# A streaming residual convolution on one core: every tenth row transfer is split into 120 and 8 rows

## The edit

Six loads (halves 10, 20, ..., 60) and six stores (halves 5, 15, ..., 55) are issued as two transfers each, one of the first 120 rows and one of the last 8. Both parts count up the same semaphore, and the values waited for are counted from the parts. Everything else stays.

```diff
--- before.py
+++ after.py
@@ -166,7 +166,8 @@
 
 
         def loads(h):
-            return 16 * (h // SLOTS + (h % SLOTS >= HALVES))
+            first = h % SLOTS if h % SLOTS >= HALVES else h % SLOTS + SLOTS
+            return 16 * sum(len(load_parts(g)) for g in range(first, h + 1, SLOTS))
 
         def here(eng, h, first, last):
 
@@ -186,20 +187,30 @@
         def c_banks(h, g):
             return ab_ps if h == STEPS - 1 and g == 1 else c_ps
 
+
+        def load_parts(h):
+            return [(0, 120), (120, P)] if h >= SLOTS and h % 10 == 0 else [(0, P)]
+
+        def store_parts(h):
+            return [(0, 120), (120, P)] if h % 10 == 5 and h + 1 < STEPS else [(0, P)]
+
         def stored(h):
-            return 16 * (h // SLOTS + 1)
+            return 16 * sum(len(store_parts(g)) for g in range(h % SLOTS, h + 1, SLOTS))
 
         block = ctx.enter_context(nc.Block())
 
         @block.sync
         def _(sp):
             def load(h):
-                wait(sp, x_stored[h % SLOTS], stored(h) - 16)
-                sp.dma_start(half(h), dram(x_d, h)).then_inc(x_loaded[h % SLOTS], 16)
+                if h >= SLOTS:
+                    sp.wait_ge(x_stored[h % SLOTS], stored(h - SLOTS))
+                for a, b in load_parts(h):
+                    sp.dma_start(half(h)[a:b], dram(x_d, h)[a:b]).then_inc(x_loaded[h % SLOTS], 16)
 
             def store(h):
                 sp.wait_ge(c_added, GROUPS * (h + 1))
-                sp.dma_start(dram(out_d, h), half(h)).then_inc(x_stored[h % SLOTS], 16)
+                for a, b in store_parts(h):
+                    sp.dma_start(dram(out_d, h)[a:b], half(h)[a:b]).then_inc(x_stored[h % SLOTS], 16)
 
             def store_group(h, g):
                 sp.wait_ge(c_added, GROUPS * h + g + 1)
```

## What the kernel has to compute

```python
def reference(x, w1, b1, wk, bk, b_adap, w_fuse, b_fuse):
    v = group_norm(x, 32 groups)                      # x: (32, 128, 96, 96) f32
    f = relu(conv1x1(v, w1, b1))                      # 128 -> 32 channels
    pooled = v.reshape(N, C, 3, 32, 3, 32).max(axis=(3, 5))
    g = relu(conv1x1(pooled, w1, b1))                 # (N, 32, 3, 3)
    W = wk[None, None, :, None, None] * g[:, :, None] + bk[None, None, :, None, None]
    y = conv3x3(f, W, padding=1, one filter bank per image) + b_adap
    return x + conv1x1(y, w_fuse, b_fuse)             # 32 -> 128 channels
```

## Where the time went without the edit

| what | value |
|---|---|
| time, median of 3 | 762.54 us (762.27 to 763.0) |
| the profiled execution's own time | 769.53 us |
| its span | 767.7 us |
| transfers | 303.61 MB, 21,192 packets, mean 395 GB/s |
| busy share: DVE, ACT, POOL, PE | 89%, 75%, 76%, 78% |
| stores of 2,304 KB | 63, median 12.4 us from issue to landing |
| loads of 2,304 KB | 62, median 17.0 us from issue to landing |

### Its profile

One profiled execution on the slowest core, in us unless ns is written; L12 is line 12 of the kernel. 1 busy time (PEld: TensorE's weight loads), 2 busy tenths in 40 slices (PEclk: granted clock), 3 DMA queues, 4 the chain that ended last, 5 costly groups with the idle time before them and its releaser, 6 DMA issues.

```text
span 767.7 us, 15952 instructions
## 1 busy us (share of the span) xinstructions
PE 601.1 (78%) x6546; PEld 283.9 (37%) x6546; DVE 683.1 (89%) x580; ACT 578.1 (75%) x704; POOL 581.2 (76%) x548
## 2 busy tenths in 40 slices
PE   0688887888788788788878878788888778887882
PEld 0233433434343343343433434343333334343341
DVE  6669998999799899897999989899998989997964
ACT  5788886888588688686887878688787868886730
POOL 5788887888688878786978878788787877886600
PEclk9989998999899899998999999899999989998997
DMA  9957999999999999999999999999999999999457
GB/s 367 430 250 299 428 422 425 392 421 419 411 401 426 422 413 414 408 416 420 393 422 424 418 425 409 423 391 416 430 420 429 413 426 389 416 418 410 209 245 310
DMA packets 21192, 303.61 MB, mean 395 GB/s; under 512 B 2368, under 2 KB 4224, under 8 KB 5120
## 3 DMA queue, kind: packets, MB, share of 16 engines
q1 hardware_dynamic: 20448, 302.00, 94.6%
q10 hardware_dynamic: 672, 0.59, 0.2%
HBM read 151.59 MB, written 150.99 MB: 394 GB/s over the span
## 4 chain that ended last, share of the span: by engine, by line
DMA 45%; DVE 29%; PE 16%; issue 5%; ACT 1%; POOL 0%; DVEq 0%; SPq 0%; POOLq 0%
DMA x_sb<-x_in 27%; DVE x_sb L434 18%; DMA x_out<-x_sb 18%; DVE strip_max L396 10%; PE ab_ps L496 8%; PE c_ps L537 5%; PE c_ps L544 1%; PE c_ps L561 1%; PE c_ps L550 1%; DVE tapsel L422 1%; ACT squares L323 1%; DVE fbias L417 0%; ACT sums L332 0%; DVE tapw L427 0%; PE ab_ps L495 0%
## 5 line engine op out<-in xcount | busy, mean ns | idle before, releaser
L434 DVE SCALAR_TENSOR_TENSOR x_sb<-c_ps,zbias,x_sb 128x1536 f32<-128x1536 f32 x191 | 344.3, 1802 | 7.6 <-PE c_ps L537 7.6
L396 DVE TENSOR_REDUCE strip_max<-x_sb 128x3 f32<-128x1536 f32 x192 | 333.0, 1737 | 1.4 <-DMA x_sb<-x_in 1.2
L248 POOL TENSOR_TENSOR sums<-sums,x_sb 128x1152 f32<-128x1152 f32 x120 | 316.5, 2637 | 7.1
L323 ACT ACTIVATE squares<-x_sb,ref 128x2304 bf16<-128x2304 f32 x128 | 282.5, 2207 | 6.5 <-DMA x_sb<-x_in 4.2
L537 PE MATMUL c_ps<-fields,tapw 32*128 32x384 f32 x1528 | 190.8, 548 | 49.5 <-DVE x_sb L434 47.0
L248 POOL TENSOR_TENSOR sums<-x_sb 128x1152 f32<-128x1152 f32 x60 | 158.8, 2647 | 47.4 <-DMA x_sb<-x_in 47.3
L341 ACT ACTIVATE f_sb<-ab_ps,fbias 128x480 f32<-128x480 f32 (+1 forms) x192 | 121.3, 635 | 94.8 <-PE ab_ps L496 89.9
L496 PE MATMUL ab_ps<-x_sb,w_fold 128*32 128x480 f32 (+2 forms) x1536 | 181.2, 603 | 2.9 <-ACT fields L352 2.9
L514 PE MATMUL ab_ps<-f_sb,stw 128*32 128x294 f32 x1536 | 108.3, 414 | 0.8 <-ACT f_sb L341 0.8
L537 PEld LDWEIGHTS c_ps<-fields,tapw 32*128 32x128 f32 x1528 | 68.7, 188 | 108.8 <-DVE x_sb L434 107.4
L525 PE MATMUL ab_ps<-s_sb,const_sb 32*128 32x288 f32 x1536 | 104.6, 400 | 0.7 <-ACT s_sb L347 0.7
(11 more groups left out here) (48 smaller groups left out, 281.5 us busy)
## 6 DMA issues: line engine op xcount, KB each, us to landing
x_out<-x_sb SPq DMA_DIRECT2D x63, 2304.0 KB, 12.4
x_sb<-x_in SPq DMA_DIRECT2D x62, 2304.0 KB, 17.0
x_sb<-x_in SPq DMA_DIRECT2D x6, 768.0 KB, 8.9
x_out<-x_sb SPq DMA_DIRECT2D x3, 768.0 KB, 6.7
const_sb<-const_in ACTq DMA_DIRECT2D x1, 353.5 KB, 10.5
const_sb<-const_in ACTq DMA_DIRECT2D x1, 128.0 KB, 5.0
w_sb<-w_in ACTq DMA_DIRECT2D x1, 64.0 KB, 8.5
vec_sb<-vec_in ACTq DMA_DIRECT2D x1, 2.5 KB, 6.6
```

The costliest lines, as they stand in the source:

```text
L248: nc.gpsimd.tensor_tensor(to, quarter(h, 0) if j == 1 else to, quarter(h, j), ALU.add).then_inc(summed, 1)
L323: nc.scalar.activation(squares[:], half(h)[:, j * QPIX:(j + 1) * QPIX], ACT.Square, bias=ref[:, m % NX:m % NX + 1], scale=-1.0, accum_out= ...
L396: nc.vector.tensor_reduce(strip_max[:, p, :], blocks, AX.XY, ALU.max).then_inc(maxed, 1)
L434: nc.vector.scalar_tensor_tensor(part, c_banks(h, g)[:, :, 0:GPIX], zbias[:], part, ALU.add, ALU.add).then_inc(c_added, 1)
```

## Timing with the edit

The kernel now needs 6.5% more time.

| | median | ratio to before |
|---|---|---|
| before | 762.77 us (762.27 to 767.12) | |
| changed | 813.18 us (808.75 to 815.59) | 1.0645, 95% interval 1.0598 to 1.0692 |

That is 0.0645 x 762.77 = 49 us, or 4.1 us for each of the 12 transfers that were split.

What follows compares the result with a forecast made beforehand. The prediction took the transfers to bound the kernel from about 100 to 700 us. It summed 762.5 + 8.5 (extra rows on eight engines) - about 2 (slack) = 769.0 us, 8 in 10 between 763.0 and 771.5.

Steps and rivals of the forecast that it cites:

- What bounds the kernel: From about 100 to 700 us the transfers bound the kernel, with 16 engines 1.00 busy at 415 GB/s.
- No cost of the second issue: In the queue, 12 added issues bring no bytes and can hide in waits of 495.9 us.
- How the rows are dealt: In each split transfer, 120 rows go as 8 on each of 15 engines, the last 8 as one on each of 8.
- the price of a row: On each of 16 busy engines, a row of 18,432 bytes takes 0.71 us at 415 GB/s.
- the extra row of the eight engines: Over the 12 split transfers, the same eight engines carry 12 more rows, 8.5 us in all.
- The slack and the sum: In the drain from 710 to about 714 us, up to 3.7 us may be absorbed; about 2 us was taken off.
- The forecast of slower: Whole kernel slower by over 0.2%: chance 0.80, forecast 769.0 us.
- The other side: If the relieved engine holds back every transfer, 96 fewer rows save at least 3.7 us: about 758 us; faster had chance 0.12.

## Review

### Why the prediction was wrong

**The main cause, in the measured numbers.** The changed kernel takes 813.18 us in place of 762.77 us (ratio 1.0645, so 49 us). For about 12 us behind the first split load all transfer engines are busy, but they move some 219 GB/s where the kernel before moves 411 GB/s: a row of 18,432 bytes takes 1.41 us on its engine and not 0.70 us. The reason, shown for cuts into 64 and 64 rows and taken over from there to 120 and 8, is which partitions of the on-chip buffer are in flight together. With the same 12 transfers cut into partitions 0 to 63 and 64 to 127 the kernel lost 40 us (ratio 1.0524). With the blocks kept and other rows of device memory it still lost 35 us (1.0451). With the memory side of that run and the even, then the odd partitions it lost nothing (1.0002). These three move the same bytes in as many parts over 16 engines with even shares.

The Trainium skill, "SBUF — State Buffer", section "Door 1: The DMA port swizzle", says why this can be: partitions are put on 16 ports in groups of four, and "DMA bandwidth depends on **how many of the 16 SBUF ports your partitions reach**." By it partitions 0 to 63 reach only 8 ports, the 64 even partitions all 16, and the last 8 rows of a half (120 to 127) two. The trace agrees where it can: 218 GB/s with the block of 64, 427 GB/s with every second partition, about half and whole. By the same table partitions 0 to 119 reach all 16 ports, so the number of ports reached doesn't explain the 120-row parts, which alone still ran at 230 GB/s (100 to 104 us): there the measurement decides. The Trainium skill, "DMA: Bandwidth & Descriptors", section on the descriptor swizzle, adds that in a transfer of 128 partitions each engine writes one port of its own. The trace doesn't name ports or say which engine had which row. So that 15 engines with 8 rows each meet each other on the ports is a reading that would fit, and not itself seen: no run has other rows on 15 engines, or contiguous rows of nearly a whole half on 16.

**What bounds the kernel** was right: the transfers do from 100 to 700 us, with all 16 engines busy. A delay of the transfers comes out at the end: the rate over that stretch fell from 415 to 392 GB/s, and the matmul that first reads each newly loaded image waited 73.7 us in all for its load, not 34.1 us, in a span longer by 41.7 us.

**No cost of the second issue** was right as far as it was tried. Cut in two across the row length, with all 128 rows in both parts, the same 12 transfers gave 765.44 us beside 764.76 us (1.0017).

**How the rows are dealt** was right as a count. With 120 rows on 15 engines and 8 rows on 8, the two parts send 15 + 8 signals in place of 16, so 12 x 7 = 84 more packets. The queue shows 20532 after and 20448 before, exactly 84 more.

**The step that failed** was the price of a row: "eight engines carry 12 more rows, 12 x 0.71 = 8.5 us". It took 0.71 us per row as a property of the engine. That price holds while transfers of all 128 rows are in flight (0.70 us). Behind the split load a row took 1.41 us, twice that, and the 120-row part was given no cost at all. The term that was missing is larger than the one that was there: issued alone, with the last 8 rows left out, the 120-row parts cost 20 us (ratio 1.0264, 13 to 27 us), although 1.77 MB less were moved, which is worth 4.3 us at 415 GB/s. The 8-row parts, which the prediction priced at 0.71 us each, go with the other 29 us (22 to 36), 2.4 us each by difference. That difference holds their own bytes and the extra row of the eight engines as well, which were not measured by themselves.

**The slack and the sum.** The prediction took off about 2 us for engines that finish early and allowed that rows pass faster with one engine less. Rows passed slower. The forecast of slower was right, with 6.5 us for a loss of 49 us, and the upper end of the range, 771.5 us, is 37 us short of the fastest execution.

**The other side**, that one engine holds back all the others and is relieved, which would make the kernel faster, was not what happened. With rows 120 to 127 of the twelve halves neither loaded nor stored, no engine had more rows than before and one had none of them, and the kernel was still 20 us slower (ratio 1.0264).

### What to carry to other kernels

Keep a large transfer at 128 partitions over 16 engines, and if it must be cut, cut it along the row (no loss here) or by every second partition (no loss here), not into blocks of partitions (40 us here for 12 cuts into 64 and 64). Where all transfer engines are busy, price a reshaped transfer by the rate that its own shape reaches, and look at busy share and GB/s together: a share that stays near 1.00 while the rate halves means that each row takes longer, not that there is more to do.

### What was not expected of the hardware

- A regular cut of the rows isn't a mild disturbance: twelve transfers of about 130 lost 49 us of 763, although the bytes are the same and no wait is on a new semaphore.
- Even against odd partitions and lower against upper block are both 64 and 64 rows over 16 engines: 427 GB/s and 218 GB/s in the same ten microseconds, ratios 1.0002 and 1.0524.
- Eight rows of 18,432 bytes (144 KB) are dearer than their size: 29 us (22 to 36) over twelve of them by difference, 2.4 us each, where at 415 GB/s their bytes take 0.36 us and a whole transfer of 128 rows takes 8 x 0.70 = 5.6 us. Whether it is their place, side by side, or their size was not tried.
- In the changed kernel a split store, which reads the partitions, disturbs less than a split load, which writes them: 344 GB/s for 16 us behind the first split store, 229 GB/s for 14 us behind the first split load. With only the six loads split the kernel lost 33 us (23 to 42) of the 49 us.
